# Routing of three token batches shared between GpSimd and VectorE in a fused attention and mixture-of-experts kernel

**Trace summary.** The page is one execution under the profiler, slowest core; times in us unless marked ns, Lnnn a source line. Parts: engine busy times, 40 slices in busy tenths (PEclk is TensorE's granted clock), DMA queues, the critical chain, the costliest instruction groups (busy, mean ns, idle before and its releaser), DMA issues. The chain is left out here.

```text
span 1251.6 us, 36032 instructions
## 1 busy us (share of the span) xinstructions
PE 1210.4 (97%) x14392; PEld 897.8 (72%) x14392; DVE 959.4 (77%) x1938; ACT 880.6 (70%) x1879; POOL 672.1 (54%) x814
## 2 busy tenths in 40 slices
PE   4899999999999999999999999999999999988998
PEld 2577777777777777777777777777777767766777
DVE  5877777777777777777777777777777878998775
ACT  2677777777777777777777777777777787864221
POOL 1665555555555556555565555555565555533343
PEclk9999999999999999999999999999999999999999
DMA  7212221122222222112211222222221221204231
GB/s 199 52 44 49 48 52 35 37 53 52 52 52 52 53 52 52 44 48 48 52 33 38 52 53 52 53 52 52 53 48 48 48 48 42 46 2 118 65 117 42
DMA packets 39526, 68.42 MB, mean 55 GB/s; under 512 B 8161, under 2 KB 18465, under 8 KB 39361
## 3 DMA queue, kind: packets, MB, share of 16 engines
q1 hardware_dynamic: 35136, 64.03, 20.6%
q10 hardware_dynamic: 4224, 2.10, 0.5%
HBM read 13.54 MB, written 2.23 MB: 13 GB/s over the span
## 5 line engine op out<-in xcount | busy, mean ns | idle before, releaser
L656 DVE TENSOR_REDUCE neg_max<-s_ps 128x1 f32<-128x1024 f32 x512 | 621.3, 1214 | 240.1 <-PE s_ps L923 239.7
L373 POOL TENSOR_SCALAR probs<-probs,rden 128x128 f32<-128x128 f32 (+7 forms) x512 | 376.5, 749 | 468.8 <-DVE rden L673 468.8
L461 ACT COPY probsT<-turned 128x128 f32<-128x128 f32 (+7 forms) x512 | 325.4, 636 | 201.3 <-PE turned L937 200.8
L452 ACT ACTIVATE probs<-s_ps,neg_max 128x1024 f32<-128x1024 f32 (+7 forms) x512 | 380.8, 744 | 63.8 <-DVE s_ps L662 36.9
L962 PE MATMUL o_ps<-probsT,v 128*64 128x128 f32 (+1 forms) x3456 | 293.9, 308 | 0.0
L937 PEld LDWEIGHTS turned<-ident,probs 64*128 64x128 f32 x4608 | 204.0, 138 | 110.3 <-issue 70.4
L962 PEld LDWEIGHTS o_ps<-probsT,v 128*64 128x64 f32 x3456 | 212.1, 137 | 93.4 <-issue 70.0
L937 PE MATMUL turned<-ident,probs 64*128 64x64 f32 x4608 | 238.8, 227 | 5.2 <-POOL probs L373 3.7
L923 PE MATMUL s_ps<-k_high,q_high 64*128 64x512 f32 x512 | 233.5, 456 | 9.5 <-DMA k_low_swap<-k_low 6.6
L923 PE MATMUL s_ps<-k_high_swap,q_high_swap 64*128 64x512 f32 x512 | 233.5, 456 | 0.3 <-ACT probs L452 0.2
L923 PE MATMUL s_ps<-k_low_swap,q_high_swap 64*128 64x512 f32 x512 | 202.0, 395 | 0.0
(11 more groups left out here) (162 smaller groups left out, 1436.6 us busy)
## 6 DMA issues: line engine op xcount, KB each, us to landing
q_high_swap<-q_high SPq DMA_DIRECT2D x64, 256.0 KB, 3.5
q_low_swap<-q_low SPq DMA_DIRECT2D x64, 256.0 KB, 4.4
k_high_swap<-k_high SPq DMA_DIRECT2D x64, 128.0 KB, 2.2
k_low_swap<-k_low SPq DMA_DIRECT2D x64, 128.0 KB, 2.3
probsT<-weight_rows SPq DMA_DIRECT2D x64, 128.0 KB, 3.1
stream<-in_L_attn_x SPq DMA_DIRECT2D x4, 512.0 KB, 6.1
out<-wqk ACTq DMA_DIRECT2D x8, 256.0 KB, 2.3
wo<-in_L_attn_Wo SPq DMA_DIRECT2D x1, 512.0 KB, 6.7
```

The source lines that it names most:

```text
L373: nc.gpsimd.tensor_scalar(pr[:, 0:(t + 1) * P], pr[:, 0:(t + 1) * P], rden[:, s % STEPS:s % STEPS + 1], 1.0, ALU.mult, ALU.mult).then_inc( ...
L452: nc.scalar.activation(probs[s % P_SLOTS][:, 0:(t + 1) * P], s_ps[k][:, 0:(t + 1) * P], ACT.Exp, bias=neg_max[:, s % STEPS:s % STEPS + 1], ...
L461: nc.scalar.copy(probsT[group % 3][:, row:row + t + 1, block % 2, :].rearrange("p j (r q) -> p r j q", r=2), turned[:, :, 0:(t + 1) * DH]. ...
L656: nc.vector.tensor_reduce(neg_max[:, s % STEPS:s % STEPS + 1], s_ps[k][:], AX.X, ALU.max, negate=True)\
```

**Timings so far.**

- median of 3 runs: 1252.59 us (1252.14 to 1253.52)
- profiled execution, its own time: 1253.35 us
- span of its trace: 1251.6 us
- TensorE busy: 1210.4 us (97%)
- VectorE busy: 959.4 us (77%)
- ScalarE busy: 880.6 us (70%)
- GpSimd busy: 672.1 us (54%)
- mean granted TensorE clock: 0.99

**Reference program.**

```python
scores = sigmoid(x @ gate_w.T)                 # N x 8
scores_c = scores + correction_bias
group_scores = sum of both scores_c in each of 4 groups
keep the 2 best groups, set the other scores_c to 0
topk_idx = top_k(scores_for_choice, 4)         # ties: lower index first
topk_w = scores at topk_idx; topk_w /= sum(topk_w) + 1e-20; topk_w *= 2.5
y = (silu(x @ Wg[e]) * (x @ Wu[e])) @ Wd[e]    # for each expert e, width 64
out = sum over e of y[e] * cw[e] + shared expert(x)
```

**Patch.** Batches 1, 2 and 3 are routed by two engines. VectorE keeps the comparisons, the thresholds, the picking and the reciprocal; GpSimd takes the sums and products between them, and the row reductions become halvings by additions. The pieces are spread over the steps: batch 1 from the drain into groups 0 and 1, batch 2 over groups 1 to 3, batch 3 over groups 3 to 5; each handover has a semaphore. The normalisation of the last eight tiles, the turns of tiles 6 and 7, the logits of batch 3 and the turns of the weights move with them. In the drain TensorE's order changes: products with the values go between the transposes, the first step of the second half goes ahead of the last transpose, and the turn of batch 0's weights goes behind it, into the other bank.

```diff
@@ gpsimd
+            def route_sums(b):
+                if b < 2:
+                    pool.wait_ge(f_sigmoid, b + 1)
+                else:
+                    pool.wait_ge(f_scores, b + 1)
+                link(nc.gpsimd.tensor_tensor(biased[:], scores[b % 2][:],
+                                             bias_all[:].unsqueeze(1).to_broadcast([P, TB, E]), ALU.add))
+                nc.gpsimd.tensor_tensor(group_score[:], by_group[:, :, :, 0], by_group[:, :, :, 1], ALU.add)\
+                    .then_inc(r_sums, 1)
+            def rank_groups(b):
+                pool.wait_ge(r_groups_compared, b)
...
+            def break_ties(b):
+                pool.wait_ge(r_experts_compared, b)
+                link(nc.gpsimd.tensor_tensor(tie_e[:], tie_e[:], earlier[:].unsqueeze(1).to_broadcast([P, TB, E, E]),
+                                             ALU.mult))
+            def rank_experts(b):
+                link(nc.gpsimd.tensor_tensor(above_e[:], above_e[:], tie_e[:], ALU.add))
+                halve(above_e, E)
+                nc.gpsimd.tensor_tensor(rank_e[:], above_e[:, :, :, 0], above_e[:, :, :, 1], ALU.add)\
+                    .then_inc(r_experts_ranked, 1)
...
+            route_sums(1)
+            rank_groups(1)
+            choose(1)
             for g in range(GROUPS_F):
                 for c in range(KD):
                     weigh(g, c)
+                    if (g, c) == (0, 1):
+                        low_T(4)
+                        break_ties(1)
+                    if (g, c) == (0, 2):
+                        rank_experts(1)
...
+                    if (g, c) == (2, 1):
+                        break_ties(2)
+                    if (g, c) == (2, 2):
+                        rank_experts(2)
+                    if (g, c) == (2, 3):
+                        sum_picked(2)
+                        low_T(6)
+                    if (g, c) == (3, 0):
+                        route_weights(2)
...
+                    if (g, c) == (5, 0):
+                        route_weights(3)
@@ vector
+            def compare_experts(b):
+                dve.wait_ge(r_chosen, b)
+                other, own = (choice[:].unsqueeze(a).to_broadcast([P, TB, E, E]) for a in (2, 3))
+                nc.vector.tensor_tensor(above_e[:], other, own, ALU.is_gt)
+                nc.vector.tensor_tensor(tie_e[:], other, own, ALU.is_equal).then_inc(r_experts_compared, 1)
+            def pick(b):
+                dve.wait_ge(r_experts_ranked, b)
+                nc.vector.scalar_tensor_tensor(picked[:], rank_e[:], float(TOPK), scores[b % 2][:],
+                                               ALU.is_lt, ALU.mult).then_inc(r_picked, 1)
...
-            route_groups(1)
-            route_experts(1)
+            sigmoid_of(1)
...
                     if (g, c) == (1, 0):
-                        route_groups(2)
+                        spread(last_b, TILES)
                     if (g, c) == (1, 1):
-                        route_experts(2)
+                        invert_total(1)
...
-                    if g == 3 and c < 4:
-                        route[c](3)
+                    if (g, c) == (2, 1):
+                        compare_experts(2)
...
+                    if (g, c) == (4, 3):
+                        pick(3)
+                    if (g, c) == (4, 4):
+                        invert_total(3)
@@ tensor
+            pair = PAIRS - 1
+            transposes(PAIRS * BLOCKS - 2, FIRST_T)
+            values(pair * 4 + 2, False)
+            transposes(PAIRS * BLOCKS - 2, SECOND_T)
+            values(pair * 4 + 2, True)
+            transposes(PAIRS * BLOCKS - 1, FIRST_T)
+            pe.wait_ge(exp_done, PAIRS * STEPS - 1)
+            pe.wait_ge(w_low_ready, 1)
+            step(0, 0)
+            transposes(PAIRS * BLOCKS - 1, SECOND_T)
+            pe.wait_ge(exp_done, PAIRS * STEPS)
+            turn_weights(0, s_ps[1][0:E, :])
+            pe.wait_ge(added, 2 * PAIRS - 2)
+            project(pair, 0)
+            values(pair * 4 + 3, False)
+            values(pair * 4 + 3, True)
+            pe.wait_ge(added, 2 * PAIRS - 1)
+            project(pair, 1)
...
-                    if (g, c) == (0, 4):
+                    if (g, c) == (1, 2):
                         pe.wait_ge(f_scores, 3)
                         turn_weights(1, turned_rows)
...
-                    if (g, c) == (2, 4):
+                    if (g, c) == (3, 2):
                         pe.wait_ge(f_scores, 4)
                         turn_weights(2, turned_rows)
-                    if (g, c) == (4, 1):
+                    if (g, c) == (5, 1):
                         pe.wait_ge(f_weight_T_taken, 3)
                         turn_weights(3, turned_rows)
```

More of the change, by code:

```diff
@@ L231, in build @@
         g_link = sem("g_link")
+        f_sigmoid = sem("f_sigmoid")
+        r_sums = sem("r_sums")
+        r_groups_compared = sem("r_groups_compared")
+        r_groups_ranked = sem("r_groups_ranked")
+        r_groups_kept = sem("r_groups_kept")
+        r_chosen = sem("r_chosen")
+        r_experts_compared = sem("r_experts_compared")
+        r_experts_ranked = sem("r_experts_ranked")
+        r_picked = sem("r_picked")
+        r_total = sem("r_total")
+        r_link = sem("r_link")
         f_rtotal = sem("f_rtotal")
@@ L385, in split, with link, halve @@
                                         high[m % 2][:, half(c)].bitcast(F32), ALU.subtract).then_inc(low_ready, 1)
+            links = [0]
+            def link(ins):
+                links[0] += 1
+                ins.then_inc(r_link, 1)
+                pool.wait_ge(r_link, links[0])
+            by_group = biased[:].rearrange("p t (g s) -> p t g s", s=GS)
+            def halve(above, n):
+                while n > 2:
+                    n //= 2
+                    link(nc.gpsimd.tensor_tensor(above[:, :, :, 0:n], above[:, :, :, 0:n], above[:, :, :, n:2 * n],
+                                                 ALU.add))
@@ new lines, in rank_groups @@
+            def rank_groups(b):
+                pool.wait_ge(r_groups_compared, b)
+                link(nc.gpsimd.tensor_tensor(tie_g[:], tie_g[:],
+                                             earlier[:, 0:NG, 0:NG].unsqueeze(1).to_broadcast([P, TB, NG, NG]),
+                                             ALU.mult))
+                link(nc.gpsimd.tensor_tensor(above_g[:], above_g[:], tie_g[:], ALU.add))
+                halve(above_g, NG)
+                nc.gpsimd.tensor_tensor(rank_g[:], above_g[:, :, :, 0], above_g[:, :, :, 1], ALU.add)\
+                    .then_inc(r_groups_ranked, 1)
@@ new lines, in choose @@
+            def choose(b):
+                pool.wait_ge(r_groups_kept, b)
+                nc.gpsimd.tensor_tensor(choice[:].rearrange("p t (g s) -> p t g s", s=GS), by_group,
+                                        keep_g[:].unsqueeze(3).to_broadcast([P, TB, NG, GS]), ALU.mult)\
+                    .then_inc(r_chosen, 1)
+            def break_ties(b):
+                pool.wait_ge(r_experts_compared, b)
+                link(nc.gpsimd.tensor_tensor(tie_e[:], tie_e[:], earlier[:].unsqueeze(1).to_broadcast([P, TB, E, E]),
+                                             ALU.mult))
@@ new lines, in rank_experts, with sum_picked @@
+            def rank_experts(b):
[3 more added lines that the diff above has]
+                    .then_inc(r_experts_ranked, 1)
+            def sum_picked(b):
+                pool.wait_ge(r_picked, b)
+                sums = tie_e[:, :, 0, :]
+                link(nc.gpsimd.tensor_tensor(sums[:, :, 0:4], picked[:, :, 0:4], picked[:, :, 4:8], ALU.add))
+                link(nc.gpsimd.tensor_tensor(sums[:, :, 0:2], sums[:, :, 0:2], sums[:, :, 2:4], ALU.add))
+                link(nc.gpsimd.tensor_tensor(total[:], sums[:, :, 0], sums[:, :, 1], ALU.add))
+                nc.gpsimd.tensor_scalar(total[:], total[:], TOPK_EPS, 1.0, ALU.add, ALU.mult).then_inc(r_total, 1)
@@ L387, in low_T, with route_weights @@
+            def route_weights(b):
+                pool.wait_ge(f_rtotal, b + 1)
+                at_least(pool, f_weight_T, b - 1)
+                link(nc.gpsimd.tensor_scalar(picked[:], picked[:], ROUTED_SCALE, 1.0, ALU.mult, ALU.mult))
+                nc.gpsimd.tensor_tensor(weight[b % 2][:], picked[:], rtotal[:].unsqueeze(2).to_broadcast([P, TB, E]),
+                                        ALU.mult).then_inc(f_weight, 1)
             def low_T(g):
@@ L414, in _ @@
                     weigh(g, c)
[L415 to L418, removed]
+                    if (g, c) == (0, 1):
[3 more added lines that the diff above has]
+                        rank_experts(1)
+                    if (g, c) == (0, 3):
+                        low_T(5)
+                    if (g, c) == (1, 0):
+                        sum_picked(1)
+                    if (g, c) == (1, 1):
+                        route_weights(1)
+                    if (g, c) == (1, 2):
+                        route_sums(2)
```

(129 more changed lines are left out.)

**Effect.** The edit cost 0.53% of the run time.

| | before | changed |
|---|---|---|
| median | 1252.59 us | 1259.21 us |
| profiled execution: time, span | 1253.35, 1251.6 us | 1258.78, 1257.1 us |
| VectorE busy | 959.4 us | 948.5 us |
| GpSimd busy | 672.1 us | 694.0 us |
| first step of group 1 to that of group 4 | 51.15 us | 48.95 us |

The change makes the kernel slower: ratio 1.0053, with an interval of 1.0042 to 1.0064. VectorE lost 11 us of work as intended, and groups 1 to 4 together became 3.7 us shorter (64.02 to 60.33 us), but group 5 became 6.85 us longer, and group 1 began 2.3 us later (1147.82 against 1145.55 us). The timeline of ScalarE after the change, as the earlier trace rows: the first steps of groups 1 and 4, the last of group 4, the first three of group 5, the first of group 6.

A forecast was written before the change was run, and what follows sets the result against it. TensorE was taken to set the second half's pace once routing is over, with stalls behind VectorE's routing. 16.5 - 5 + 1.5 = 13 us off 1252.6, rounded to 1240 us, range 1233 to 1248.

The forecast's parts named there:

- The first term: Second half, groups 0 to 4: TensorE's stalls behind VectorE's routing, about 13.5 us in groups 1 to 3, 16.5 us altogether.
- The 3 us: Groups 0 and 4 of the second half: some 3 us more of TensorE's stalls behind VectorE's routing.
- GpSimd's price: GpSimd's routing work: 18 instructions a batch, estimated at 8 to 10 us, against about 10 us free in two groups.
- The strongest way to the other side: Groups 0 to 5: small GpSimd instructions cost 0.6 us extra each, a batch 15 us; near 1257 us; slower 0.09.
- the allowance for handovers: Second half: 5 us lost to stretched VectorE operations and handovers where VectorE waits for ranks and TensorE for weights.
- Shared SBUF access: VectorE beside GpSimd's weighing: an SBUF-only operation took 1.77 us instead of about 0.7; remaining operations stretch, within the 5 us.
- The drain: Drain of the attention: the first step fills gaps such as TensorE's 0.72 us one, gaining about 1.5 us.

**Why the prediction was wrong.**

**What was forecast.** 13 us off, to 1240 us: 16.5 us of stalls in the second half to be had by taking routing off VectorE, less 5 us for handovers between the engines, plus 1.5 us in the drain. Measured: 1259.21 us against 1252.59 us, 6.6 us slower.

**Main cause.** VectorE and TensorE work in order, and the change makes both stand still, in the middle of the steps of the second half, for routing results that GpSimd doesn't have yet: VectorE at its picks of experts, TensorE behind VectorE and at its turns of the weights. VectorE's pick of batch 3 waits 2.97 us for GpSimd's ranks while the next step's sigmoid is already there (done at 1206.24 us, the pick starts at 1208.91 us); TensorE then waits 2.79 us for VectorE. With the picks of batches 2 and 3 moved one step later on VectorE, the reciprocals behind them with them, and nothing else, the kernel took 1252.81 us, 6.4 us less and the time of before. In its trace groups 2 and 3, which hold the pick of batch 2, fell by 4.3 us (by 1.9 and 2.1 us in two further runs with the same late pick), and group 5 by 1.7 us, as there the wait moved on to TensorE's turn of batch 3's weights (2.25 us). With TensorE asking for the weights of batches 1 and 3 one step later as well, it took 1249.45 us and group 5 fell to 12.90 us: a gain of 0.4% over the kernel before, with the same work on each engine as in the changed kernel that lost 0.5%.

**The first term was about right as a price.** About 13.5 us of stalls by VectorE's routing in groups 1 to 3 were forecast, by comparing these groups with a steady one, and some 3 us in groups 0 and 4. With the routing of batches 2 and 3 left out of the kernel before, it took 1238.9 us, 14.2 us less, of which 13.1 us lay in groups 1 to 3. So much is lost to this routing; no run here that still routes got it all back. The 3 us were not tested by themselves; in the changed kernel group 0 became 0.3 us shorter and group 4 1.5 us.

**GpSimd's price was close.** 8 to 10 us a batch were estimated. The rows of GpSimd's routing in the changed kernel add up to 7.7 us a batch. The strongest way to the other side was small instructions of 0.6 us beyond their elements, near 1257 us: it didn't come about, as those of 8 to 64 elements took 0.20 to 0.32 us in all. That the time came out near its 1257 us is luck and no support for it. GpSimd was busy for 8.85 us of the stalled group 5, and for 9.07 us of the same group when the picks and turns stood later and it took 12.90 us.

**The step that failed: the allowance for handovers.** 5 us were set down, from no row, as if each handover cost its own latency. What counts is who waits in order behind it. Groups 0 to 5 were to become 11.5 us shorter, 16.5 less 5; they went from 89.0 to 91.9 us. With the first term taken at its full 16.5 us, the handovers and what they drew behind them cost about 19 us instead of 5, as an estimate from these two figures. TensorE's waits for VectorE and GpSimd behind the first two steps of the second half, before and after:

```profile
PE s_ps L1088 <- DVE probs L820: 5.5, 5, 2.3
PE s_ps L1088 <- DVE heads L820: 3.2, 2, 2.3
```

```profile
PE s_ps L1245 <- DVE probs L971: 3.9, 3, 2.8
PE turned L1143 <- DVE xT L810: 3.4, 1, 3.4
PE turned L1240 <- POOL weight L464: 1.7, 1, 1.7
```

Columns: total us, number, longest. L820 and L971 are VectorE's second multiplication, L810 its normalisation, L464 the routing weights. 8.7 us of waits became 9.0 us: they were exchanged, not removed. The 3.44 us one shows how far a wait spreads: TensorE waited for a normalised tile that has nothing to do with routing, but stood behind the pick of batch 2 in VectorE's order:

```profile
1176.60 1.27 DVE L863 SCALAR_TENSOR_TENSOR picked<-rank_e,scores 128x64 f32<-128x64 f32 x1 [1.45 <-POOL rank_e L449]
1177.78 0.59 DVE L810 TENSOR_SCALAR xT<-stream,mean,rstd 128x128 f32<-128x128 f32 x2
```

With that pick one step later the wait was 1.35 us. A count of the work moved to another engine can't show this; following each result from where it is made to the place in the other engine's order where it is asked for would have. In group 4 the ranks of batch 3 need a product (1.28 us), a weighing, GpSimd's product of a step with the routing weights (1.29 us), and 2.9 us of sums on GpSimd, in order; VectorE asks for them right behind the multiplications of one step later, 2.97 us too early.

**This wait of TensorE cost more than its length.** Before the 2.79 us wait its products of 512 columns are 0.23 us apart; behind it they are 0.43 us apart, the lower of its two clock levels, 1.2 instead of 2.4 GHz:

```profile
1208.19 0.39 PE L1246 MATMUL s_ps<-q_high_swap,q_low 128*128 128x512 f32 x1
1208.42 0.40 PE L1247 MATMUL s_ps<-q_low_swap,q_high 128*128 128x512 f32 x1
...
1212.20 0.63 PE L1246 MATMUL s_ps<-q_high_swap,q_low 128*128 128x512 f32 x1
1212.63 0.63 PE L1247 MATMUL s_ps<-q_low_swap,q_high 128*128 128x512 f32 x1
```

Group 5 had a mean granted clock of 0.81. The step behind the wait, with its down products and turned weights, took 5.58 us from sigmoid to sigmoid, where the same work at full clock took 3.37 us when the picks and TensorE's turns of the weights stood a step later. So group 5 lost 6.85 us: 2.79 us of waiting, 0.87 us for the turn of the weights that was moved into it (3.37 us against 2.50 us for a step without one), and 3.2 us, the rest, with TensorE at the lower clock, 2.2 us of it in that one step (5.58 less 3.37). The allowance for handovers had no term for this. Not each wait draws such a fall: with the picks one step later the wait of 1.35 us was left in group 2, and groups 2 and 3 had a mean granted clock of 1.00.

**Shared SBUF access.** The prediction expected VectorE's remaining operations to be stretched beside GpSimd, and they are: the picks took 1.27 us beside a weighing and 0.23 us when GpSimd held the weighing back. The Trainium skill (SBUF — State Buffer, "SBUF: two separate sides") tells of a port pair that VectorE and GpSimd share as an exclusive lock, also for a VectorE operation with two SBUF inputs against a GpSimd one that reads SBUF. The pick has two, and the traces agree: the pick that started at 1208.91 us and the weighing that started at 1208.83 us both took 1.27 us. But with this removed for batches 2 and 3 the kernel still took 1258.3 us: a microsecond a time, in a place where the idle time ahead of it was 1.45 and 2.98 us.

**The drain.** 1.5 us were forecast as a gain. With the drain put back as it was the changed kernel took 1257.73 us, 1.5 us less, and with late picks besides 1252.13 us, 0.7 us less than with late picks alone. Neither is well clear of the spread, but no run shows the gain, and by these two the new order cost something instead. Its rows show a wait of 1.81 us of TensorE for ScalarE's copy of the heads, where before it waited 0.75 us at a transpose: the products with the values were put ahead of the transpose that used to run during that copy.

**What the prediction overlooked.** Batch 1 was routed in the drain before, where VectorE had little else to do. After the change VectorE is idle there, and GpSimd behind it:

```profile
1130.62 0.69 DVE L805 TENSOR_TENSOR stream<-m_ps,stream 128x512 f32<-128x512 f32 x1 [6.80 <-PE m_ps L1063]
...
1131.79 0.45 POOL L427 TENSOR_TENSOR tie_g<-tie_g,earlier 128x128 f32<-128x128 f32 x1 [7.68 <-DVE tie_g L848]
```

VectorE's first comparison of batch 1 stands behind this addition, and GpSimd, which had the sums of batch 1 at 1124 us, waits 7.68 us for it. So a batch that had been routed when the second half began now runs through groups 0 and 1, and TensorE waits 1.68 us for its weights. That is read from the trace; batch 1 alone was not put back.

**What stays open.** The best version here, 1249.45 us with late picks and late turns, is still 10.5 us above the kernel before without the routing of two batches. Its trace has 3.3 us of waits of TensorE for VectorE, and steps at the lower clock in groups 0 and 3 (mean granted clock 0.86 and 0.90; the kernel before had 0.87 in group 0). How these and batch 1 share in the rest was not tried.

**What to carry to other kernels.**

When work is split between two engines in order, price each handover by the place where the result is asked for, not by the work: write down when it is made, what stands ahead of it in the maker's order, and what waits behind the request in the asker's. Two requests made one step later cost nothing here and were worth 6.4 us. Count a stall of TensorE with the steps at the lower clock that can follow it: here 2.79 us of waiting drew some 3.2 us more.

**What the runs showed of the hardware.**

- GpSimd's linked instructions of 8 to 64 elements a row took 0.20 to 0.32 us and started 0.3 to 0.4 us apart; those of 128 elements took 0.46 us and those of 512 elements 1.28 us, which is about 2.1 ns for each element more. The Trainium skill (GPSIMD Engine Reference, "3.1 Elementwise — side-by-side cycle accounting") gives about 2.6 cycles an element for a tensor_tensor; at the 1.2 GHz of its specifications that would be 2.2 ns, as an estimate. The trace agrees.
- VectorE's pick of 64 elements, started within 0.1 us of a GpSimd product of 512 elements, lasted as long as that product: 1.27 us instead of 0.23 us. The pick is let go by GpSimd's ranks, and GpSimd's next product starts right behind them, so they collided each time: the three picks took 1.28, 1.27 and 1.27 us.
